# Router slot table by one-hot matrix products, mixer loads reordered, and the multiplication by C moved between scans

## What was changed

The hard router works on two groups of eight tiles. For each of the 2·8·K pairs of tile and choice, a row of C comparisons on GpSimd or VectorE marks each token's place; PE multiplies it by the one-hot experts, scaled by the lane and by the tile's first token, and adds all up in one PSUM table [E, C]. One DMA stores the table. In the mixers, cols and w_in are loaded first and x last (x was loaded in the stage before); `weigh` stands between scans 2 and 3; the gates of all batches but the last are made at state 14, not 7.

```diff
+    TILES = 8
+    GROUPS = NT // TILES
+    RING = 16
+        self.PER = self.TILES * K
...
+    def by_pool(self, n):
+        return n < self.PER or n % 2 == 0
+    def store(self, sp):
+        sp.wait_ge(self.table_ready, 2)
+        sp.dma_start(self.g.slot_token[0:self.E * self.C].rearrange("(e c) a -> e (c a)", e=self.E), self.table[:]).then_inc(self.table_stored, 16)
+        sp.wait_ge(self.table_stored, 17)
...
     def count(self, pe, r):
-        for j in range(Q):
-            pe.matmul(self.psC[:, j, :], self.g.earlier[:], self.mask[:, j, :], start=True, stop=False)
-            for tile in range(j):
-                pe.matmul(self.psC[:, j, :], self.g.ones[:], self.mask[:, tile, :], start=False, stop=False)
-            last = pe.matmul(self.psC[:, j, :], self.g.ones[:], self.before[:], start=False, stop=True)
+        pe.matmul(self.psC[:], self.g.earlier[:], self.mask[:], start=True, stop=False, skip_group_check=True)
+        for tile in range(R - 1):
+            later = R - 1 - tile
+            pe.matmul(self.psC[:, tile + 1:R, :], self.g.ones[:], self.mask[:, tile, :].unsqueeze(1).broadcast_to([P, later, E]),
+                      start=False, stop=False, skip_group_check=True)
+        pe.matmul(self.psC[:], self.g.ones[:], self.before[:].unsqueeze(1).broadcast_to([P, R, E]),
+                  start=False, stop=True, skip_group_check=True).then_inc(self.counted, 1)
+    def enter(self, pe, ns):
+        for n in ns:
...
+            pe.matmul(self.psT[:], self.lanes_of[:, r, i, :], at, start=(n == 0), stop=False)
+            pe.matmul(self.psT[:], self.tiles_of[:, r, i, :], at, start=False, stop=(n == 2 * self.PER - 1)).then_inc(self.entered, 1)
+    def on_pe(self, pe):
+        half = self.PER // 2
+        self.count(pe, 0)
+        self.enter(pe, range(half))
+        self.count(pe, 1)
+        self.enter(pe, range(half, 2 * self.PER))
+    def on_act(self, act):
...
+            act.activation(self.lanes_of[:, r, :, :], self.onehot[:], ACT.Copy, scale=self.lane[:])
+            for j in range(R):
+                ks = slice(j * K, (j + 1) * K)
+                last = act.activation(self.tiles_of[:, r, ks, :], self.onehot[:, ks, :], ACT.Copy, scale=float((r * R + j) * P))
+    def place_at(self, eng, dst, n):
+        return eng.tensor_scalar(dst, self.places[:], self.place[:, n // self.PER, n % self.PER:n % self.PER + 1], None, ALU.is_equal)
+    def on_dve(self, dve, own):
+        for r in range(self.GROUPS):
+            self.choose(dve, own, r)
+        dve.wait_ge(self.entered, 2 * self.PER + 1)
+        dve.tensor_copy(self.table[:], self.psT[:]).then_inc(self.table_ready, 1)
...
-    def scatter(self, pool):
...
-                        pool.indirect_dma_start(table, bass.IndirectOffsetOnAxis(ap=self.slot_i[:, s, j, k:k + 1], axis=0),
-                                                self.tok_i[:, s, j:j + 1], None).then_inc(self.scattered[s], 16)
+    def on_pool(self, pool):
...
+        for n in range(2 * self.PER):
+            if self.by_pool(n):
...
+                self.place_at(pool, self.at_pool[:, o % self.RING, :], n).then_inc(self.at_pool_ready, 1)
@@ mixer
-                for dst, src in ((w_in[:], w["in_projT"]), (w_x[:], w["x_projT"]), (w_dt[:], w["dt_projT"]), (cols[:], w["cols"])):
-                    sp.dma_start(dst, src).then_inc(weights_in, 16)
+                sp.dma_start(cols[:], w["cols"]).then_inc(cols_in, 16)
+                sp.dma_start(w_in[:], w["in_projT"]).then_inc(w_in_ready, 16)
...
                 load_context(0)
+                for dst, src in ((w_x[:], w["x_projT"]), (w_dt[:], w["dt_projT"])):
+                    sp.dma_start(dst, src).then_inc(weights_in, 16)
+                if x_in is not None:
+                    sp.dma_start(g.x[:], x_rows).then_inc(x_in, 16)
                 store_rows(0)
...
-                        if n == 7:
+                        if n == (14 if more else 7):
                             gates(b)
...
                         scan(b, n, (0, 1))
...
+                        if s:
+                            weigh(s - 1)
                         scan(b, n, (2, 3))
...
-                        if s:
-                            weigh(s - 1)
```

More of the change, by code:

```diff
@@ L176, in _ @@
                     sp.wait_ge(z_stored, 16 * NG + 1)
+                if router:
+                    router.store(sp)
             @block.vector
@@ L216, in _ @@
                 if router:
[L217 to L221, removed]
+                    router.on_dve(dve, own)
             @block.scalar
@@ L237, in _ @@
                 if router:
-                    with act.Fori(0, NG) as r:
-                        router.exponentials(act, r)
+                    router.on_act(act)
             @block.tensor
@@ L256, in _ @@
                 if router:
-                    with pe.Fori(0, NG) as r:
-                        router.count(pe, r)
+                    router.on_pe(pe)
             @block.gpsimd
@@ L262, in _ @@
                 if router:
-                    router.scatter(pool)
+                    router.on_pool(pool)
 def of_group(ap, r):
@@ L281, in __init__ @@
         self.eps = eps
-        self.STEPS = 36 if keep_overflow else 37
+        self.PER = self.TILES * K
     def allocate(self, st):
-        E, K = self.E, self.K
+        E, K, C, R, PER = self.E, self.K, self.C, self.TILES, self.PER
         self.wg = st.sb("wg", [P, KD, E])
@@ L288, in allocate @@
         self.iota_i = st.sb("iota_i", [P, E], I32)
[L289 to L303, removed]
+        self.places = st.sb("places", [P, C])
+        self.places_i = st.sb("places_i", [P, C], I32)
+        self.lane = st.sb("lane", [P, 1])
+        self.lane_i = st.sb("lane_i", [P, 1], I32)
+        self.logits = st.sb("logits", [P, R, E])
+        self.best = st.sb("best", [P, R, 8])
+        self.which = st.sb("which", [P, R, 8], U32)
+        self.e_all = st.sb("e_all", [P, R, E])
+        self.e_best = st.sb("e_best", [P, R, 8])
+        self.per_token = st.sb("per_token", [P, 5, R])
+        self.small = st.sb("small", [P, 5, R, K])
+        self.place = st.sb("place", [P, self.GROUPS, PER])
+        self.onehot = st.sb("onehot", [P, PER, E])
+        self.masked = st.sb("masked", [P, PER, E])
+        self.mask = st.sb("mask", [P, R, E])
         self.group_sum = st.sb("group_sum", [P, E])
         self.before = st.sb("before", [P, E])
-        self.slot_i = st.sb("slot_i", [P, 2, Q, K], I32)
-        self.psR = st.ps("psR", [P, NG, 512])
-        self.psC = st.ps("psC", [P, Q, E])
+        self.lanes_of = st.sb("lanes_of", [P, self.GROUPS, PER, E], BF16)
+        self.tiles_of = st.sb("tiles_of", [P, self.GROUPS, PER, E], BF16)
+        self.at_pool = st.sb("at_pool", [P, self.RING, C], BF16)
+        self.at_dve = st.sb("at_dve", [P, PER // 2, C], BF16)
+        self.table = st.sb("table", [E, C], I32)
+        self.psR = st.ps("psR", [P, self.GROUPS, 512])
+        self.psC = st.ps("psC", [P, R, E])
+        self.psT = st.ps("psTable", [E, C])
         self.router_in = st.sem("router_in")
@@ L315, in allocate, with order_of @@
         self.exps_done = st.sem("exps_done")
+        self.onehot_ready = st.sem("onehot_ready")
+        self.tokens_ready = st.sem("tokens_ready")
         self.mask_ready = st.sem("mask_ready")
         self.counted = st.sem("counted")
[L318 to L321, removed]
+        self.placed = st.sem("placed")
+        self.at_pool_ready = st.sem("at_pool_ready")
+        self.at_dve_ready = st.sem("at_dve_ready")
+        self.entered = st.sem("entered")
+        self.table_ready = st.sem("table_ready")
+        self.table_stored = st.sem("table_stored")
+    def by_pool(self, n):
+        return n < self.PER or n % 2 == 0
+    def order_of(self, n):
+        if n < self.PER:
+            return n
+        return self.PER + (n - self.PER) // 2 if n % 2 == 0 else (n - self.PER) // 2
     def load(self, sp):
         sp.dma_start(self.wg[:], self.gateT).then_inc(self.router_in, 16)
+    def store(self, sp):
+        sp.wait_ge(self.table_ready, 2)
+        sp.dma_start(self.g.slot_token[0:self.E * self.C].rearrange("(e c) a -> e (c a)", e=self.E), self.table[:]).then_inc(self.table_stored, 16)
+        sp.wait_ge(self.table_stored, 17)
     def prepare(self, dve, own):
@@ L328, in prepare @@
         own.step(dve.tensor_copy(self.iota[:], self.iota_i[:]))
-        own.step(dve.tensor_copy(self.tok[:], self.first_tok[:]))
-        own.step(dve.tensor_copy(self.dump[:], self.dump_i[:]))
+        own.step(dve.tensor_copy(self.lane[:], self.lane_i[:]))
+        own.step(dve.tensor_copy(self.places[:], self.places_i[:]))
         own.link(dve.memset(self.before[:], 0.0))
     def logits_of(self, pe, t, zT, taken):
-        E = self.E
+        E, R = self.E, self.TILES
         pe.wait_ge(taken[t % 2], t // 2 + 2)
         for k in range(KD):
```

(135 more changed lines are left out.)

18 lines of the change are left out of this document (3 added, 15 removed).

## What the kernel has to compute

```python
# mixer: for each of 4 batches, 512 channels, 16 states, along 512 positions
state = state * exp(d_t * A) + (d_t * u_t) * B_t
y_t   = sum over states of state * C_t
# router: E, K, C = 32, 4, 512 in round 0;  64, 8, 128 in round 2
logits = x @ gate_w.T                      # [2048, E]
topk_w, topk_ids = top_k(softmax(logits), K)
place = how many earlier (token, choice) pairs chose the same expert
slot  = expert * C + place                 # dropped where place >= C
buf[slot] = x[token]                       # the experts' inputs
```

## The kernel as it stood

| what | value |
|---|---|
| median of 3 runs | 5272.14 us (5260.47 to 5279.51) |
| profiled execution, its own time | 5271.51 us |
| its span in the profile, mean granted TensorE clock | 5269.6 us, 0.884 |
| busy share of the span: PE, DVE, ACT, POOL | 79%, 62%, 35%, 37% |
| first mixer: DVE begins on its weights' diagonals, after x, w_in, w_x, w_dt and cols have come in | 17.24 us |
| first mixer: `m_u` Silu begins, which the first scan needs | 44.42 us |
| POOL TENSOR_TENSOR, 128x1024 f32, mean of one | 2379 ns |
| ACT in the mixer: load of a table, Silu of 2048 columns, four gates | 1.28, 1.91, 2.93 us |
| PE product of 128x512 f32 at full granted clock, mean of one | about 0.43 us |

### Its profile

The page is one execution under the profiler, slowest core; times in us unless marked ns, Lnnn a source line. Parts: engine busy times, 40 slices in busy tenths (PEclk is TensorE's granted clock), DMA queues, the critical chain, the costliest instruction groups (busy, mean ns, idle before and its releaser), DMA issues. The chain is left out here.

```text
span 5269.6 us, 51651 instructions
## 1 busy us (share of the span) xinstructions
PE 4149.7 (79%) x16123; PEld 2839.0 (54%) x16123; DVE 3243.8 (62%) x4371; ACT 1835.5 (35%) x3145; POOL 1974.4 (37%) x1647
## 2 busy tenths in 40 slices
PE   5778647999965787668888681399795999999698
PEld 2333246777722333256666441155574788888577
DVE  5888834555556888838566544022484777777632
ACT  3454314444303455321111220011363555555422
POOL 3555342212153555322222106411362676666100
PEclk8888858999987888869988885699997999999899
DMA  2110005555441111010010000499893222222100
GB/s 72 33 36 29 24 26 175 188 187 189 147 139 45 34 33 32 14 36 24 28 43 17 29 34 1 121 306 299 259 325 110 81 78 76 79 79 68 56 1 32
DMA packets 208487, 471.89 MB, mean 90 GB/s; under 512 B 33449, under 2 KB 35305, under 8 KB 202800
## 3 DMA queue, kind: packets, MB, share of 16 engines
q1 hardware_dynamic: 168240, 357.15, 21.2%
q0 software_dynamic: 40064, 112.46, 6.9%
HBM read 368.10 MB, written 101.41 MB: 89 GB/s over the span
## 5 line engine op out<-in xcount | busy, mean ns | idle before, releaser
L603 POOL TENSOR_TENSOR m_h<-m_du,m_b_rows 128x1024 f32<-128x1024 f32 x256 | 602.7, 2379 | 476.6 <-PE m_psY L656 314.8
L861 DVE TENSOR_TENSOR_SCAN m_h<-m_psD,m_h 128x512 f32<-128x512 f32 x512 | 587.5, 1202 | 100.4 <-ACT m_psD L772 93.1
L656 PE MATMUL m_psY<-m_h,ident 128*128 128x512 f32 x1024 | 530.4, 661 | 0.0
L772 ACT ACTIVATE m_psD<-m_delta,m_A 128x512 f32<-128x512 f32 x512 | 350.3, 690 | 462.6 <-DVE m_h L861 446.2
L656 PEld LDWEIGHTS m_psY<-m_h,ident 128*128 128x128 f32 x1024 | 205.9, 210 | 276.9 <-issue 276.9
L1016 POOL DMA_INDIRECT e_xg<-z_rows,e_idx x128 | 126.0, 984 | 484.6 <-PE e_psT L1043 388.2
L866 DVE TENSOR_TENSOR m_h<-m_h,m_psC 128x2048 f32<-128x2048 f32 x128 | 289.5, 2262 | 1.8 <-PE m_psC L651 1.8
L650 PE MATMUL m_psC<-m_c_high,m_pick 48*128 48x512 f32 x128 | 69.5, 543 | 270.1 <-DVE m_h L866 270.0
L437 POOL DMA_INDIRECT slot_token<-n_tok_i,n_slot_i x192 | 190.7, 993 | 205.4 <-DVE n_tok L405 129.6
L128 POOL TENSOR_TENSOR e_h_low<-e_hidden,e_h_high 128x512 fp32r<-128x512 f32 x64 | 92.5, 1447 | 461.8 <-ACT e_h_high L1804 461.8
L2037 PE MATMUL e_psG<-e_z_high,e_wa_high 128*128 128x512 f32 x448 | 181.5, 405 | 65.9 <-POOL e_wa_low L128 65.9
(11 more groups left out here) (422 smaller groups left out, 11015.0 us busy)
## 6 DMA issues: line engine op xcount, KB each, us to landing
m_b_rows<-m_rows_of_b SPq DMA_DIRECT2D x128, 256.0 KB, 3.2
e_wa<-in_L_ffn_w SPq DMA_DIRECT2D x32, 1024.0 KB, 6.1
slot_rows<-e_out SPq DMA_DIRECT2D x32, 1024.0 KB, 4.3
e_wa<-in_L_ffn_w_gate SPq DMA_DIRECT2D x64, 384.0 KB, 5.4
e_wa<-in_L_ffn_w_up SPq DMA_DIRECT2D x64, 384.0 KB, 6.8
e_wb<-in_L_ffn_w_down SPq DMA_DIRECT2D x64, 384.0 KB, 10.5
e_wb<-in_L_ffn_w SPq DMA_DIRECT2D x32, 512.0 KB, 6.3
slot_rows<-e_out SPq DMA_DIRECT2D x64, 256.0 KB, 10.3
```

The lines of the kernel that those rows point to most:

```text
L603: pool.tensor_tensor(h[:, s % SLOTS, ets, :], du[:, b % 2, ets, :], b_rows[:, n % 4, :].unsqueeze(1).broadcast_to([P, 2, L]), ALU.mult).th ...
L656: last = pe.matmul(psY[:, et, :], g.ident[:], h[:, s % SLOTS, et, :], start=False, stop=(n == NS - 1), skip_group_check=True)
L772: act.activation(psD[:, k % 2, :], delta[:, b % 2, et, :], ACT.Exp, scale=A[:, et, n:n + 1]).then_inc(decayed, 1)
L861: dve.tensor_tensor_scan(row, psD[:, et % 2, :], row, 0.0, ALU.mult, ALU.add).then_inc(scanned, 1)
```

## Timing with the edit

The edit saved 3.2% of the run time.

| what | before | after |
|---|---|---|
| median | 5269.58 us (4 runs) | 5102.22 us (4 runs, 5083.32 to 5120.61) |
| ratio after / before, 95% interval | | 0.9682 (0.9637 to 0.9727) |
| profiled execution, span and mean granted TensorE clock | 5269.6 us, 0.884 | 5118.9 us, 0.894 |

A forecast was written before the change was run, and what follows sets the result against it. GpSimd's scatter was taken to set the end of both hard routers. Savings of 38 + 107 + 10 + 3 + 4 = 162 us gave a forecast of 5110 us, range 5075 to 5150.

The forecast's parts named there:

- The second router: Second hard router (n5): without the scatters, places at about 3185 and 3228 us, table read near 3262; about 107 us saved.
- The first router: First hard router (n1): PE's 128 products end near 760 us, table read near 768; 35 to 40 us saved.
- The condition: Both routers: GpSimd's 48 and 96 comparisons stay hidden if one takes no more than half its 2.4 us 1024-column multiply.
- The loads: Mixer starts: VectorE and PE start 10 us sooner but x lands later, 3 us; 4 us for the second mixer's start.
- The gates: Both mixers: scans wait 6.65 us behind gates, hidden three times per mixer at state 14; 5 us net each.
- The multiplication by C: Mixers, fourth scan: without the multiplication after it, Silu, the logarithm and last gates show about 2 us more each.

## Afterwards

### Why the prediction was right in its sum, and where its terms were not

The prediction was 5110 us, 162 us saved; measured were 5102.22 us, 167 saved. The main cause is the one it named: GpSimd's 64 and 128 indirect DMAs for the slot table are gone, and with them the only work that was left at the end of each router. With the routers alone changed the kernel took 5136.62 us against 5267.06, so 130 of the 167 us are theirs. The terms were off by more than the sum.

- The second router, 107 us predicted: 116 us in the trace of the whole change (248.5 to 132.2 us), 113 in that of the routers alone. The times of the steps were right: the places of the two groups of eight tiles were put at about 3185 and 3228 us and came at 3153.6 and 3194.2, which with 34 us less before them is 3187 and 3228. The way from the filled table to its first read was put too long, at 12 us; it took 4 (3214.9 to 3218.9). But GpSimd's comparisons, which were to stay hidden, filled the whole stretch here too: 96 of them lasted 60.5 us without a gap, and with half of TensorE's products the table came no sooner (61.2 us after the first comparison, 61.3 with all). That the last of them ended where the products were expected to end was luck.
- The first router, 35 to 40 us predicted: 22 us. The step that failed is that TensorE's 128 products end the table and that GpSimd's comparisons stay hidden, on the condition that one takes no more than half of a 1024-column multiply's 2.4 us. A comparison of 512 columns took 1.56 us, and up to 1.98 us beside VectorE's, so 48 of them last 76 us, where 58 us were counted from the first places to the end of the products. With one TensorE product for each pair instead of two, the table came no sooner (77.3 us after the first comparison in both). The condition was stated; the price was a guess from another instruction.
- On the same price the Trainium skill, "GPSIMD Engine Reference", section "Engine selection", says of elementwise work that GpSimd is about twice as slow for two-input operations and that "1-input is roughly line-rate". This trace does not agree for this instruction, which has one tensor as its input: 1.56 us for 512 columns, 3.0 ns a column, against 2.4 us for 1024, 2.3 ns, of the two-input multiply. Without the fixed share it is still 2.5 ns a column, an estimate from 0.59 us for 128 columns and 1.56 us for 512.
- The loads, 3 us in the first mixer and 4 in the second: the first scans came 7.2 and 3.4 us sooner in the traces, and the loops behind them were as long as before. In the medians the loads brought 11 us (5136.62 to 5125.35), but the ratios to before, 0.9748 and 0.9733, have intervals that overlap. The first term was too small because x was thought to arrive later behind the weights; it came at 22.14 us, where the statistics had begun at 22.41 before, so they cost nothing.
- The gates, three waits of 6.65 us in each mixer, were to be hidden, and with new costs elsewhere 5 us net were counted for each mixer. With the multiplication by C in its old place, moving them brought 18 us in the medians (5125.35 to 5107.02) and 10 us in each loop of the traces. But only about 3 us of the 10 are waits of VectorE that went: the wait for Silu two states later grew from 3.8 to 5.6 us, and smaller waits came up. About 7 us go with TensorE's granted clock, which the prediction did not count: in the third batch it stayed at 0.50 with the gates at state 7 (146.5 us) and did not with the gates moved (140.1 us). The same mixer code without that fall took 139.8 us for this batch. What keeps the clock up stays open.
- The multiplication by C, a cost of about 2 us at Silu, the logarithm and the last gates: this step failed. With the gates at state 14 in both, scans wait 5.0 us behind Silu with the new place and 5.6 with the old; at the state behind the last gates they wait 2.65 and 2.67 us, and behind the logarithm no scan waits in either. Whether the new place gains is not shown: with the multiplication put back the kernel took 5107.02 us against 5102.22, within the intervals. The traces show a gain and a loss. A batch in which TensorE's clock is soon back was 136.1 us long with the new place; with the old it was 138.7 to 140.0 us in the first mixer and 136.9 to 141.1 in the second. But the new place makes TensorE wait 2.6 us for the steps' input at state 11, in every batch; behind it the granted clock fell to 0.50 and stayed there for the rest of states 11 to 13 in 8 of 12 batches, against 1 of 12 with the old place, and such a batch is 143.3 us long.
- The two moves do not add up: with the multiplication moved and the gates left at state 7, the one execution took 5104.53 us, about as much as with the gates moved alone (5107.02) or with both (5102.22). A single execution does not show that either is enough.

By the medians the scan loops brought 23 us (5125.35 to 5102.22) where 10 were counted, and the loads 11 where 7 were; the second router brought 6 to 9 us more than predicted, the first 16 less. The sum came out right because the terms that were too small and the one that was too large nearly cancelled.

### What to carry to other kernels

A chain of many small indirect DMAs on GpSimd, at a median of 0.97 us each here and with nothing beside it, is worth replacing by dense products even when these do far more arithmetic. But price the new helper work by its own instruction and engine: what moved to GpSimd was the new end of both routers. And a wait taken away ahead of another wait on the same engine pair is worth only what the next one leaves of it: two waits of 10.5 us became one of 5.6 us, and the batch was 2.2 us shorter. Before such a gain is put down to the wait, compare the granted clock of the same batch in both traces: here the clock carried more of it than the wait.

### What the runs showed of the hardware

- A comparison on GpSimd stood still under a VectorE instruction with two inputs in SBUF. In the second router the comparisons follow each other at 0.58 us, but one that began 0.13 us after VectorE's comparison of 4096 columns (4.42 us) lasted 4.76 us and ended 0.47 us after it; TensorE waited for it:

```profile
3163.67 4.42 DVE L451 TENSOR_TENSOR n_onehot<-n_iota,n_small 128x4096 f32<-128x4096 f32 x1
...
3168.61 0.12 PEld L390 LDWEIGHTS n_psTable<-n_at_pool,n_lanes_of 128*64 128x64 bf16 x1 [4.55 <-POOL n_at_pool L415]
```

The Trainium skill, "SBUF — State Buffer", section "Who interferes with whom", says that a VectorE instruction with two SBUF inputs contends with a GpSimd instruction that reads SBUF. The trace agrees with its 4.76 us; under VectorE's masked products, which have one input in PSUM, the comparisons stayed at 0.60 us.

- In the mixers the granted TensorE clock fell to 0.50 behind the same wait of 2.6 us in every batch of the changed kernel; in one batch of six it was soon back at 1.00, in five it stayed low for some 20 us. Staying low cost 7.2 us each time, in a stage that VectorE paces: the products that others wait for took 2.07 us a pair instead of 1.12.
- The same cost came without that wait: in the third batch of a mixer, with the mixers as before the change, the clock stayed low in five of six loops, and the batch took 146.5 us instead of 139.8.
